# An eight-core state-space block: determinants' growth moved off TensorE, a rearranged front, divisors by logarithm

## The edit

- The growth 1 + dt kd + dt² A was a matmul per half tile, then a logarithm. Now GpSimd multiplies dt²/(1 + dt kd) with A, ScalarE takes ln(1 + .) in place; the term of dt kd that this leaves out per head is put back through the factors that go with the weights.
- The 1e-8-guarded division: square root, add, multiply and reciprocal become four ScalarE passes (Ln, Exp, Ln, Exp) and one multiply of VectorE.
- Front: 11 warm-up matmuls instead of 14; the transposed input is copied half by ScalarE, half by VectorE; dt_bias is added by a one-row matmul; the caps stand before the exponentials; channel half 1 is convolved by four matmuls with weights multiplied by the taps on GpSimd, half 0 as before on VectorE; two broadcast loads are new.
- GpSimd sums nine groups and weighs thirteen, all weighings behind all sums; ScalarE's order and the places of its stores are new; VectorE sums seven groups instead of six.

```diff
-SUMMED = UNITS // 2 - 6
-WEIGHED = UNITS // 2 - 4
+SUMMED = UNITS // 2 - 7
+WEIGHED = UNITS // 2 - 3
 SPAN = 8
-BEFORE_EXP = {0: 0, 1: 2, 2: 4, 3: 5, 5: 8, 7: 11}
-BEHIND_EXP = {0: 1, 1: 3, 3: 6, 4: 7, 5: 9, 6: 10, 7: 12}
+BEFORE_EXP = {2: 3, 3: 4, 5: 7, 6: 8, 7: 9}
+BEHIND_LN = {0: 1, 1: 2, 3: 5, 4: 6, 7: 10}
+BEHIND_SUM = {0: (4,), 1: (), 2: (), 3: (), 4: (5,), 5: (6,), 6: (7,)}
 WARM = 9
-FIRST_WARM = 14
+FIRST_WARM = 11
 AHEAD = 1
...
     return bass.AP(tensor=v.tensor, offset=v.offset, ap=[list(v.ap[0]), [WIN, G4], [2 * N, 2], [2 * N, 2], [N, 2], [1, N]])
 
 
-def divisors(dve, m, rn, t, done, before):
+def divisors(dve, m, rn, t, done):
 
     own = slice(4 * t, 4 * t + 4)
     w = m["W"][:, HG * t:HG * (t + 1)].rearrange("p (g u) a -> p g (u a)", u=2)
-    dve.scalar_tensor_tensor(out=rn, in0=m["nr"][:, own], scalar=NORM_EPS, in1=w, op0=ALU.add, op1=ALU.mult).then_inc(done, 1)
-    dve.wait_ge(done, before + 1)
-    dve.reciprocal(rn, rn).then_inc(done, 1)
+    dve.tensor_tensor(rn, m["nr"][:, own], w, ALU.mult).then_inc(done, 1)
+
+
+def over_norms(act, m, t, done):
+
+    v, squares = m["nr"][:, 4 * t:4 * t + 4], m["ss"][:, 4 * t:4 * t + 4]
+    act.activation(v, squares, ACT.Ln, bias=m["guard"][:, 0:1]).then_inc(done, 1)
+    act.wait_ge(done, 4 * t + 1)
+    act.activation(v, v, ACT.Exp, scale=0.5).then_inc(done, 1)
+    act.wait_ge(done, 4 * t + 2)
+    act.activation(v, v, ACT.Ln, bias=m["guard"][:, 1:2]).then_inc(done, 1)
+    act.wait_ge(done, 4 * t + 3)
+    act.activation(v, v, ACT.Exp, scale=-1.0).then_inc(done, 1)
 
 
...
+        dve.wait_ge(s["xnT_ready"], TILES)
+        dve.tensor_copy(xp[:, T // 2:], XT[1]).then_inc(s["xnT_late"], 1)
         dve.wait_ge(s["dk_ready"], 1)
-        raw = DK[:, 0:TILES * PCOL].rearrange("p (t c) -> p t c", c=PCOL)[:, :, 0:H]
-        dve.tensor_tensor(dt[:].rearrange("p (t h) -> p t h", h=H), raw,
-                          dtb[:].unsqueeze(1).broadcast_to([P, TILES, H]), ALU.add).then_inc(s["biased"], 1)
-        dve.wait_ge(s["exp2"], 2)
-        dve.tensor_scalar(e2[:], e2[:], BIG, None, ALU.min).then_inc(s["capped"], 1)
-        add_tap(0, 2)
+        raw = DK[:, 0:TILES * PCOL].rearrange("p (t c) -> p t c", c=PCOL)
+        dve.tensor_scalar(e2[:, 1].rearrange("p (t h) -> p t h", h=H), raw[:, :, H:PCOL], -CAP, None, ALU.max).then_inc(s["capped"], 1)
+        dve.tensor_scalar(e2[:, 0].rearrange("p (t h) -> p t h", h=H), raw[:, :, 0:H], CAP, None, ALU.min).then_inc(s["capped"], 1)
         dve.wait_ge(s["ln2"], 2)
         dve.tensor_scalar(dt[:], e2[:, 0], DT_MIN, DT_MAX, ALU.max, ALU.min).then_inc(s["dt"], 1)
         dve.wait_ge(s["dt"], 1)
         dve.wait_ge(s["kd"], 1)
         dve.scalar_tensor_tensor(out=fm[:], in0=kd[:], scalar=K_MAX, in1=dt[:], op0=ALU.mult,
                                  op1=ALU.mult).then_inc(s["fm"], 1)
-        add_tap(0, 1)
...
+        add_tap(0, 2)
         for n in range(2):
             dve.wait_ge(s["exF"], n + 1)
             dve.tensor_tensor(ab[:, n], dt[:], ex[:, n], ALU.mult).then_inc(s["ab"], 1)
-        for tap in (2, 1, 0):
-            add_tap(1, tap)
-        dve.reciprocal(rdt[:], dt[:]).then_inc(s["rdt"], 1)
-
+        add_tap(0, 1)
+        dve.wait_ge(s["abT_ready"], 1)
+        dve.tensor_scalar(nalpha[:], ABT[0][:, 0:P], -1.0, None, ALU.mult).then_inc(s["abT_taken"], 1)
+        dve.wait_ge(s["abT_ready"], 2)
+        dve.tensor_copy(beta[:], ABT[1][:, 0:P]).then_inc(s["abT_taken"], 1)
+        add_tap(0, 0)
 
         dve.wait_ge(s["id_stored"], 16)
         dve.wait_ge(s["abT_taken"], 2)
...
-        def project_value(c):
-            pe.matmul(CONV[c][:], w_in[:, DI + PCOL + c * P:DI + PCOL + (c + 1) * P], xp[:]).then_inc(s["raw"], 1)
+        def convolve(tap):
+
+            back = KC - 1 - tap
+            mm = pe.matmul(CONV[1][:, back:], tap_w[:, tap], xp[:, 0:T - back], start=(back == 0), stop=(tap == 0))
+            if tap == 0:
+                mm.then_inc(s["raw"], 1)
 
...
             pe.matmul(GATE[1][:, 0:P], k.ident[:], k.ident[:])
...
+            pe.transpose(XT[t // 2][:, t % 2 * P:(t % 2 + 1) * P], xn[:, t, :], k.ident[:]).then_inc(s["xnT_ready"], 1)
+        pe.wait_ge(s["dtb_loaded"], 16)
+        pe.wait_ge(s["consts"], 6)
+        pe.matmul(DK[:, 0:TILES * PCOL], ones_le[0:1], dtb[0:1].unsqueeze(1).broadcast_to([1, TILES, PCOL]), start=True, stop=False)
+        pe.wait_ge(s["w_loaded"], 32)
...
-            mm = pe.matmul(DK[:, t * PCOL:(t + 1) * PCOL], xp[:, t * P:(t + 1) * P], w_in[:, DI:DI + PCOL])
+            if t == 0:
+                pe.wait_ge(s["xnT_taken"], 1)
+            if t == TILES // 2:
+                pe.wait_ge(s["xnT_late"], 1)
+            mm = pe.matmul(DK[:, t * PCOL:(t + 1) * PCOL], xp[:, t * P:(t + 1) * P], w_in[:, DI:DI + PCOL],
+                           start=False, stop=(t == TILES - 1))
         mm.then_inc(s["dk_ready"], 1)
-        for c in range(2):
-            project_value(c)
-        project_gate(0)
+        pe.matmul(CONV[0][:], w_in[:, DI + PCOL:DI + PCOL + P], xp[:]).then_inc(s["raw"], 1)
+        pe.wait_ge(s["tap_weights"], 1)
+        convolve(KC - 1)
...
         pe.wait_ge(s["lf"], 1)
         pe.matmul(CUM[:, 0:P], ones_lt[:], lf[:]).then_inc(s["LF"], 1)
         pe.matmul(CUM[:, P:2 * P], ones_le[:], lf[:]).then_inc(s["LF"], 1)
...
+            pe.transpose(ABT[n][:, 0:P], ab[:, n] if n < 2 else ex[:, 1], k.ident[:]).then_inc(s["abT_ready"], 1)
+
+        convolve(KC - 2)
         for n in range(2):
             pe.wait_ge(s["ab"], n + 1)
             turn_factor(n)
-        project_gate(1)
-        pe.wait_ge(s["exF"], 3)
+        for tap in range(KC - 3, -1, -1):
+            convolve(tap)
+        pe.wait_ge(s["exF"], 2)
         pe.wait_ge(s["abT_taken"], 1)
         turn_factor(2)
...
-        mm.then_inc(s["pfT_ready"], 1)
-        flat = AB[:].rearrange("p h n -> p (h n)")
-        pe.wait_ge(s["AB"], 1)
-        pe.wait_ge(s["pfT_taken"], 1)
-        growth(0)
+        for c in range(2):
+            project_gate(c)
...
-            if 0 < g < 2 * TILES:
-                pe.wait_ge(s["D"], g)
-                growth(g)
...
             project_unit(pe, g, 0)
-            if g == 0:
-                project_unit(pe, g, 1)
             if t < TILES:
                 pe.wait_ge(s["lng"], g + 1)
+                if g == 0:
+                    pe.wait_ge(s["factors_taken"], 1)
+                else:
+                    pe.wait_ge(s["D"], g)
                 pe.matmul(DET[:], ones_le[:], lng[:, t % 2, q * 512:(q + 1) * 512]).then_inc(s["LG"], 1)
-            if g > 0:
-                project_unit(pe, g, 1)
+            project_unit(pe, g, 1)
...
-            act.activation(lng[:, t % 2, q * 512:(q + 1) * 512], DET[:], ACT.Ln).then_inc(s["lng"], 1)
+            own = lng[:, t % 2, q * 512:(q + 1) * 512]
+            act.wait_ge(s["growth"], 2 * t + q + 1)
+            act.activation(own, own, ACT.Ln, bias=1.0).then_inc(s["lng"], 1)
...
+        act.dma_start(m["u"][:, 0:TILES // 2].rearrange("p t c -> p (t c)"),
+                      ins["dw"][P:].rearrange("(a c) n -> a (c n)", a=1).broadcast_to([P, P * KC])).then_inc(s["w_loaded"], 16)
+        act.dma_start(Ab[:], ins["A_log"].rearrange("(a h) n -> a h n", a=1).broadcast_to([P, H, N])).then_inc(s["Ab_loaded"], 16)
...
-        act.wait_ge(s["xnT_ready"], TILES)
-        act.copy(xp[:], XT[:]).then_inc(s["xnT_taken"], 1)
-        act.wait_ge(s["alog_loaded"], 16)
-        act.activation(alog[0:H, :], alog[0:H, :], ACT.Exp).then_inc(s["aexp"], 1)
+        act.wait_ge(s["xnT_ready"], TILES // 2)
+        act.copy(xp[:, 0:T // 2], XT[0]).then_inc(s["xnT_taken"], 1)
...
+        act.wait_ge(s["capped"], 1)
+        act.activation(e2[:, 1], e2[:, 1], ACT.Exp, scale=-1.0).then_inc(s["exp2"], 1)
+        act.wait_ge(s["capped"], 2)
+        act.activation(e2[:, 0], e2[:, 0], ACT.Exp).then_inc(s["exp2"], 1)
+        act.wait_ge(s["exp2"], 1)
...
-        act.mul(conv[:, 1], CONV[1][:], dw[:, 1, KC - 1:KC]).then_inc(s["tap1"], 1)
+        act.wait_ge(s["lf"], 1)
+        act.activation(shrink[:], lf[:], ACT.Exp, scale=-1.0).then_inc(s["shrink"], 1)
         act.wait_ge(s["LF"], 2)
         act.activation(ex[:, 0], CUM[:, 0:P], ACT.Exp).then_inc(s["exF"], 1)
         act.activation(ex[:, 1], CUM[:, P:2 * P], ACT.Exp, scale=-1.0).then_inc(s["exF"], 1)
...
         act.preload_act_table_set("silu_and_others")
+        act.wait_ge(s["tap0"], KC)
+        act.activation(m["valueT"][:, 0], conv[:, 0], ACT.Silu, bias=db[:, 0:1]).then_inc(s["value"], 1)
+        act.wait_ge(s["raw"], 2)
+        act.activation(m["valueT"][:, 1], CONV[1][:], ACT.Silu, bias=db[:, 1:2]).then_inc(s["value"], 1)
...
+        store_low(act, 0)
         act.preload_act_table_set("natural_log_exp_and_others")
+        det_log(0, 0)
+        for c in range(2):
+            act.wait_ge(s["uT_ready"], c + 1)
```

(174 more changed lines are left out.)

70 lines of the change are left out of this document (16 added, 54 removed).

## The program it belongs to

```python
# first of four layers; T tokens, H=32 heads, N=32 states, DH=8; x is the layer-normed input
params = proj[..., 2*DI:].reshape(B, T, H, 2)
conv  = dw_bias + sum(xp[:, k:k+T, :] * dw_weight[:, k] for k in range(4))
value = silu(conv)
dt = clip(softplus(params[..., 0] + dt_bias), 1e-4, 0.1)
kd = 0.5 * sigmoid(params[..., 1])
A  = exp(A_log)
bc = einsum('bti,oi->bto', value, W_bc).reshape(B, T, H, 4, N)
bc = bc / (sqrt(sum(bc*bc, -1, keepdims=True)) + 1e-8)
Bz, Bx, Cz, Cx = bc[..., 0, :], bc[..., 1, :], bc[..., 2, :], bc[..., 3, :]
def step((z, s), t):
    S = 1 / (1 + dt*kd + dt*dt*A)
    z = S * (z - dt*A*s + dt*(Bz*u))
    s = s + dt*z + dt*(Bx*u)
    y = Cz.z + Cx.s
y = (y + skip*value) * silu(gate); x = x + y @ W_out.T
# then: ffn (ternary weights, gelu), causal attention (16 heads of 64), ffn
```

## Where the time went without the edit

| | before |
|---|---|
| time, median of 3 runs | 302.96 us (302.45 to 303.27) |
| the profiled execution's time | 302.74 us |
| its span, slowest core | 301.0 us |
| PE busy | 273.5 us (91%) |
| DVE busy | 204.3 us (68%) |
| ACT busy | 174.0 us (58%) |
| POOL busy | 152.4 us (51%) |
| first of the 128 steps / end of the last | 18.49 / 78.18 us |
| first product of the mixing | 87.74 us |

### Its profile

One profiled execution on the slowest core, in us unless ns is written; L12 is line 12 of the kernel. 1 busy time (PEld: TensorE's weight loads), 2 busy tenths in 40 slices (PEclk: granted clock), 3 DMA queues, 4 the chain that ended last, 5 costly groups with the idle time before them and its releaser, 6 DMA issues.

```text
span 301.0 us, 5645 instructions; the slowest of 8 cores (299.4 to 301.0 us)
## 1 busy us (share of the span) xinstructions
PE 273.5 (91%) x1853; PEld 177.5 (59%) x1853; DVE 204.3 (68%) x707; ACT 174.0 (58%) x351; POOL 152.4 (51%) x217
## 2 busy tenths in 40 slices
PE   6779999999999797796898899999999999999994
PEld 6433333333445565564666688889554666587883
DVE  3499999999799999899987343002757677743200
ACT  2587568659866964464553744625765767643421
POOL 1386596695976897996979500000024335450000
PEclk9999999999999999998999999999999999999999
DMA  3894333336379563669683008500000000000000
GB/s 80 232 300 180 155 142 140 137 145 205 156 206 314 151 196 106 210 187 306 214 261 134 2 8 234 174 2 0 1 0 0 2 0 2 1 3 0 2 0 17
DMA packets 27187, 34.64 MB, mean 115 GB/s; under 512 B 2581, under 2 KB 22549, under 8 KB 25621
## 3 DMA queue, kind: packets, MB, share of 16 engines
q1 hardware_dynamic: 26886, 34.15, 36.0%
q10 hardware_dynamic: 272, 0.13, 0.1%
HBM read 25.68 MB, written 8.60 MB: 114 GB/s over the span
## 4 chain that ended last, share of the span: by engine, by line
PE 45%; POOL 10%; issue 4%; DVE 3%; ACT 2%; POOLq 0%; ACTq 0%; DVEq 0%
PE banks L1252 14%; PE banks L1439 4%; PE banks L1226 4%; PE banks L1465 3%; PE banks L1451 3%; POOL det L1082 3%; PE banks L763 2%; POOL early L1063 2%; PE banks L1278 2%; PE banks L1426 2%; PE banks L1405 2%; POOL wide L1083 2%; PE banks L728 1%; POOL early L1083 1%; PE banks L1471 1%
## 5 line engine op out<-in xcount | busy, mean ns | idle before, releaser
L248 PE MATMUL banks<-wide,valueT 128*128 128x512 f32 x128 | 58.8, 600 | 0.4 <-ACT bc L259 0.4
L1736 POOL TENSOR_SCALAR pr<-pr,rs,sg 128x512 f32<-128x512 f32 (+1 forms) x32 | 20.8, 661 | 68.3 <-DVE rs L1642 68.3
L248 PEld LDWEIGHTS banks<-wide,valueT 128*128 128x128 f32 x128 | 23.5, 190 | 31.9 <-issue 31.8
L972 DVE TENSOR_TENSOR det<-banks,ring 128x1024 f32<-128x1024 f32 x32 | 38.3, 1217 | 3.3 <-POOL wide L1083 2.1
L394 DVE SCALAR_TENSOR_TENSOR banks<-ring,beta,banks 128x64 f32<-128x64 f32 x128 | 35.6, 278 | 0.0
L636 POOL TENSOR_TENSOR spare<-spare 128x512 f32<-128x512 f32 (+3 forms) x40 | 27.5, 688 | 15.2 <-ACT spare L268 12.7
L852 ACT COPY early<-banks 128x512 f32<-128x512 f32 x32 | 19.0, 594 | 28.0 <-PE banks L731 27.8
L391 DVE TENSOR_TENSOR banks<-banks,bc 128x64 f32<-128x64 f32 x128 | 28.9, 226 | 0.4
L1082 POOL TENSOR_TENSOR det<-det 128x256 f32<-128x256 f32 x32 | 23.4, 731 | 11.1 <-DVE det L972 11.1
L1252 PE MATMUL banks<-bc 128*128 128x256 f32 x128 | 28.6, 381 | 0.0
L397 DVE TENSOR_TENSOR ring<-ring,banks 128x64 f32<-128x64 f32 x128 | 27.4, 214 | 0.0
(11 more groups left out here) (227 smaller groups left out, 561.6 us busy)
## 6 DMA issues: line engine op xcount, KB each, us to landing
ring<-psi SPq DMA_DIRECT2D x15, 768.0 KB, 6.6
psi<-ring SPq DMA_DIRECT2D x7, 1024.0 KB, 4.0
wide<-in_w_bc SPq DMA_DIRECT2D x4, 1024.0 KB, 11.4
bc<-in_f_h SPq DMA_DIRECT2D x2, 1024.0 KB, 10.9
wide<-in_f_h SPq DMA_DIRECT2D x2, 1024.0 KB, 9.0
psi<-ring SPq DMA_DIRECT2D x2, 512.0 KB, 2.6
bc<-in_wkv SPq DMA_DIRECT2D x1, 1024.0 KB, 9.7
bc<-in_f_w SPq DMA_DIRECT2D x3, 256.0 KB, 6.2
```

What stands on the lines that cost most here:

```text
L248: mm = pe.matmul(k.bank[6 - g % 2 * 2 + u][:], m["valueT"][:, c, t * P:(t + 1) * P], w_bc[:, c, o:o + 4 * HN], start=(c == 0), stop=(c == 1))
L972: dve.tensor_tensor(pp[:, q % 2].rearrange("p (i b k c n) -> p i b k c n", b=2, k=2, c=2, n=N), sc.unsqueeze(4).broadcast_to([P, G4, 2, 2, ...
L1736: pool.tensor_scalar(row, row, rs[:, g % 2, sl, h:h + 1], sg[:, sl, hd:hd + 1], ALU.mult, ALU.mult).then_inc(s["scaled"], 1)
```

## Measured

New time over old: 0.9955, so close to no change.

The changed kernel took 301.94 us (median of 14 runs, 299.95 to 303.38). Its ratio to the kernel before is 0.9955, 95% interval 0.9933 to 0.9977: from 302.96 us that is 1.4 us less (302.96 x 0.0045), where 5.5 us were forecast, that is a time of 297.5 us. The ratio sets the 14 runs beside eight of the kernel before (302.45 to 304.88 us), which is why it gives more than the 1.0 us between the two medians. The profiled execution took 302.2 us, its slowest core (core 1) 300.5 us, against 302.74 and 301.0 us before.

The account below looks back on a forecast made before the run. VectorE's chain of 128 steps, with TensorE through the handover, was taken to bound the change. First mixing product 5.2 us earlier plus 0.3 us in the mixing: 302.96 - 5.5 = 297.5 us, range 295.5 to 300.4.

Parts of the forecast that it names:

- The 128 steps start near 15 us, 3.5 us earlier: Front: VectorE's 128 steps, begun at 18.49 us before, start near 15 us and end 3.5 us earlier, their number unchanged.
- The work that I counted off VectorE and off the warm-up: Front: taps and reciprocal off VectorE 3.25 us; shorter warm-up, split copy, dropped cap 1.2 us; about 1 us given back.
- The steps keep their own pace, and TensorE no longer holds the handover: Steps and handover to the mixing: steps unchanged in number; some 8 us leave TensorE's queue, which stops holding the handover.
- The eight growth matmuls at 1.12 us: TensorE: eight growth matmuls leave, one in two passes at 1.12 us, so some 8 us of its queue go.
- From the first step to the first product of the mixing 67.5 us, 1.7 us less than before: Steps through handover: GpSimd's thirteen weighings end near 81 us; VectorE's first mixing product near 82.5 us, 5.2 us earlier.
- The mixing gives 0.3 us: Mixing: three reciprocals leave VectorE, one weighing leaves GpSimd; mutual holding and a shorter record-load lead leave 0.3 us.
- The strongest way to the other side: Steps: GpSimd delivers a factor block late, VectorE and ScalarE stall, all 5.5 us and more lost: 304 us; slower 0.06.

## Review

### Why the prediction was wrong

I forecast 5.5 us; 1.4 us were measured. **The main cause is the front: two new broadcast loads, above all the 512 KB of A_log, make the loads late that the front waits for, TensorE idles, and on five of the eight profiled cores its clock then falls to half.** With both broadcasts left out, the first of the 128 steps came at 15.2 to 16.4 us on all cores, instead of 15.9 to 21.0 us, and the mean core took 295.9 us against 297.5 us with them and 300.3 us before: 4.4 us gained of the 5.5 us forecast. With the broadcast of A_log alone left out it took 296.3 us. (The means are over cores with a mean granted clock of at least 0.965. The kernels without broadcasts have constants in their place, and the time of their slowest core was not measured.)

- *The 128 steps start near 15 us, 3.5 us earlier.* This step failed. On the slowest core they start at 20.96 us, 2.5 us later than the 18.49 us of before; in the mean of the cores at 17.9 instead of 18.0 us. The work that I counted off VectorE and off the warm-up has gone: without the broadcasts the start is 0.2 to 1.4 us behind 15. In it are 0.8 us that no term had, a pair of VectorE's 128x128 products that took 1.38 us in sum instead of 0.55 us while GpSimd made its first growth product. What I left out of the sum is that the change lets TensorE wait for dt_bias ahead of everything (before, only VectorE waited for it, beside TensorE's first projections) and sends 768 KB more into the same microseconds. dt_bias took 6.89 us from issue on the slowest core. A, a second small load, held ScalarE: on another core it came 4.45 us after ScalarE had asked for it and cost 1.5 us.
- *The clock.* It was in no term. Idle for 3.56 us, TensorE ran its next matmuls at half the clock: 1.97 us for the eight parameter passes, 1.10 us on a core that had not waited. The wait's length alone does not set it: a core that waited 3.23 us still ran these passes in 1.10 us and showed the lower clock only later. On a third core the load came at 9.0 us, hardly later than on another where it came at 8.55 us, yet the steps began at 18.92 against 16.59 us, with PEclk 0.50 against 1.00.
- *The slowest core.* I summed one core's path. The lateness differs by core, 15.9 to 21.0 us for the first step, and the metric takes the worst of eight: the cores gained about 3 us in the mean, the slowest 1.4.
- *The steps keep their own pace, and TensorE no longer holds the handover.* Both hold. From the first step to the start of the last it is 59.6 us instead of 59.2 us, and behind the last step TensorE waits for ScalarE (1.62 us). The eight growth matmuls at 1.12 us come to 9 us, not to the 8 us that I wrote, but the sum does not use them.
- *From the first step to the first product of the mixing 67.5 us, 1.7 us less than before.* It failed as well: 69.0 us in the mean, against 69.3. On six of eight cores VectorE is busy without a gap once its last step's rows are copied: it now has four sums there instead of three, and a pair of small products between two SBUF operands took 1.87 us instead of 0.43 us, while GpSimd ran thirteen weighings back to back (16.07 us). Before, GpSimd was at small additions then. That the one causes the other was not run as an experiment; the durations are in the section on the hardware below. The 1.4 us more that this pair took are close to the 1.5 us by which this step missed. GpSimd's weighings ended at 83.5 us on the fastest core, not 81, though its first step came 0.9 us behind 15 us only, and a growth product took 1.05 us and not the 1.24 us that I priced.
- *The mixing gives 0.3 us.* Too low: from the first product to the end the mean core needs 211.5 us instead of 212.9 us, and 210.8 us (six undisturbed cores) without the broadcasts. Three reciprocals of 0.97 us and one weighing of 1.28 us have left VectorE and GpSimd there. Which of them gave the 1.4 us was not isolated.
- *The strongest way to the other side* that I named, GpSimd delivering a block of the steps' factors late, did not occur: VectorE's waits among all its steps come to 0.6 us. The risk was in the loads.

That the order of the loads alone does not mend it was also run: with dt_bias and A issued ahead of w_in, TensorE waited up to 4.3 us for w_in, the first steps came at 16.6 to 20.8 us, and the mean core took 298.6 us. Fourteen warm-up matmuls instead of eleven left the mean at 297.9 us. Both were run on the changed kernel with its loads. And the two loads put into the kernel before, unread, made its cores longer by 1.8 us (302.3 against 300.5 us).

### What to carry to other kernels

A diff that moves arithmetic also moves loads: list every load of the stage with its bytes and with what waits for it, and ask of the smallest one what is in flight ahead of it. A front that is a chain of short operations has no slack for half a megabyte of broadcast that is wanted only later. Where the time is that of the slowest of several cores, a change that makes one stage depend on when a load lands must be priced by the worst core, and an idle TensorE by what its next matmuls take at half the clock. When work moves from one engine to another, look at what the two do at the same time: here VectorE's own short products took up to four and a half times as long beside GpSimd's.

### What the runs showed of the hardware

- A load of 0.1 KB issued by SyncE took 6.89 us to land while 768 KB of broadcasts issued by ScalarE 2.2 to 2.8 us ahead of it were under way. Before, dt_bias (then 16 KB, issued at the same time) took 2.8 to 5.1 us on the eight cores. The Trainium skill, "DMA: Bandwidth & Descriptors", section "Issuing engines are not separate DMA queues", says that DMAs of different engines run on the same 16 DMA engines and interleave. The traces agree: another engine's queue did not keep the small load apart.
- The lateness is not the same on eight cores that run the same program: with the broadcasts the first of the 128 steps spread over 5.1 us, without them over 1.0 and 1.1 us.
- After 3.56 us without a matmul one core's TensorE showed the granted clock 0.50 (1.2 GHz) and took 1.97 us for eight 128x64 passes that took 1.10 us at 1.00 (2.4 GHz).
- Two 128x64 products of VectorE, all of whose operands lie in SBUF, took 226 and 290 ns before and 645 and 1303 ns after; a GpSimd weighing takes 1275 ns and ran throughout. The two rows (duration min/median/max in ns), of before and of after:

```profile
L407 DVE TENSOR_TENSOR phi<-ring,de x2: 226/258/290, 78.9 to 79.1; 128x64 f32<-128x64 f32 x2
```

```profile
L415 DVE TENSOR_TENSOR phi<-ring,de x2: 645/974/1303, 81.9 to 82.4; 128x64 f32<-128x64 f32 x2
```

  In the front, where GpSimd's first growth product (1.05 us) runs beside two 128x128 products, the longer of the two took 1100 ns on six of eight cores (453 and 496 ns on the others), and 1100 ns on all cores of the kernel without the broadcasts. Before and after, on one core each:

```profile
L366 DVE TENSOR_TENSOR early<-early x2: 272/276/280, 13.9 to 14.0; 128x128 f32<-128x128 f32 x2
```

```profile
L372 DVE TENSOR_TENSOR early<-early x2: 279/690/1100, 12.9 to 14.0; 128x128 f32<-128x128 f32 x2
```

  The instructions of the 128 steps, each with an operand in PSUM, kept their mean of 226 to 227, 278 and 214 ns beside GpSimd. The Trainium skill, "GPSIMD Engine Reference", section "Key points", says that GpSimd shares its SBUF interfaces with VectorE and contends with instructions that have two SBUF inputs. The durations agree.
